# Local attention: five weight packs per layer instead of two, loaded after the scores, and another order at the stages' beginnings

## The edit

Each layer's weights become five packs: q, k, v, out (Wo) and mlp (W1, W2, columns), where there were two. Packs q, k and v of layer l are issued with items 4(l-1), 4(l-1)+1 and 4(l-1)+2, each after TensorE's scores of that item; out and mlp with item 4(l-1)+3, the first after the scores, the second after the shift of the item before. ScalarE and VectorE wait for the pack of their third alone. At a stage's beginning only the first third is split ahead of the first item's input, the others behind it; GpSimd's fills have another order; one of them (the zero column of `hT`) goes to VectorE; and TensorE waits for the fills only at its first scores.

```diff
@@ LOADS
-    "l0ffn": dict(first=(("l0ffn_qkv_1", "l0ffn_split_0"),), ...
+    "l0ffn": dict(first=(), ...
+for _l in range(1, DEPTH0):
+    for _t, _k in enumerate("qkv"):
+        LOADS["l0ffn"][NT * (_l - 1) + _t] = ((f"l0ffn_{_k}_{_l}", f"l0ffn_split_{_k}_{_l - 1}"),)
 for _l in range(2, DEPTH0):
-    LOADS["l0ffn"][NT * _l - 5] = ((f"l0ffn_qkv_{_l}", f"l0ffn_split_{_l - 1}"),)
-for _l in range(2, DEPTH0):
-    LOADS["l0ffn"][NT * _l - 1] = ((f"l0ffn_rest_{_l}", f"l0ffn_{_l - 2}"), *LOADS["l0ffn"].get(NT * _l - 1, ()))
+    LOADS["l0ffn"][NT * (_l - 1) + 3] = tuple((f"l0ffn_{_k}_{_l}", f"l0ffn_{_l - 2}") for _k in ("out", "mlp"))
@@ sync
-            for pack, over in LOADS[name].get(i, ()):
+            for done, (pack, over) in zip(("S", "shifted"), LOADS[name].get(i, ())):
+                sp.wait_ge(*PE.at(i if done == "S" else i - 1, done))
                 load(nc, C, sp, pack, over)
@@ pool
-        nc.gpsimd.memset(hT[:, :, 0:1].bitcast(F32), 0.0).then_inc(filled, 1)
+        tables(0)
+        nc.gpsimd.memset(least[:, :, :], 1e-24).then_inc(filled, 1)
         nc.gpsimd.tensor_copy(mask[:, :, :], mask_f).then_inc(filled, 1)
         nc.gpsimd.memset(kT[:, :, 0:WIN], 0.0).then_inc(filled, 1)
-        tables(0)
-        nc.gpsimd.memset(least[:, :, :], 1e-24).then_inc(filled, 1)
+        nc.gpsimd.memset(hid[:, :, HC - 1, :], 1.0).then_inc(filled, 1)
         nc.gpsimd.memset(vs[:, :, :], 0.0).then_inc(filled, 1)
-        nc.gpsimd.memset(hid[:, :, HC - 1, :], 1.0).then_inc(filled, 1)
@@ act
         def upper_part(l, x):
-            eng.wait_ge(*loaded(f"qkv_{l}"))
+            eng.wait_ge(*loaded(f"{LAYER_PACKS[x]}_{l}"))
...
-        for x in range(3):
-            upper_part(0, x)
-        eng.wait_ge(filled, FILLED)
+        upper_part(0, 0)
         for p in range(ITEMS + 3):
             if exists(p):
                 keep_input(p)
+            if p == 0:
+                upper_part(0, 1)
+                upper_part(0, 2)
@@ dve
-        for x in range(3):
-            lower_part(0, x)
-        eng.wait_ge(filled, FILLED)
+        nc.vector.memset(hT[64:P, :, 0:1].bitcast(F32), 0.0).then_inc(*V("pad"))
+        lower_part(0, 0)
...
+            if p == 0:
+                lower_part(0, 1)
+                lower_part(0, 2)
+                eng.wait_ge(filled, FILLED)
@@ pe
-        eng.wait_ge(filled, FILLED)
...
             if exists(p - 1):
+                if p == 1:
+                    eng.wait_ge(filled, FILLED)
                 scores(p - 1)
```

More of the change, by code:

```diff
@@ L89, in local_fields @@
     inner = heads * 64
-    return (("wqkv", 3 * inner),), (
-        ("wo", inner // P * D), ("w1", 2 * HID), ("w2", HC * D), ("cols", 2 + 2 * HC))
+    return ((("q", inner),), (("k", inner),), (("v", inner),), (("wo", inner // P * D),),
+            (("w1", 2 * HID), ("w2", HC * D), ("cols", 2 + 2 * HC)))
+LAYER_PACKS = ("q", "k", "v", "out", "mlp")
 PACKS = {
@@ L109 @@
     for _l in range(_depth):
-        PACKS[f"{_name}_qkv_{_l}"], PACKS[f"{_name}_rest_{_l}"] = local_fields(_heads)
+        for _k, _fields in zip(LAYER_PACKS, local_fields(_heads)):
+            PACKS[f"{_name}_{_k}_{_l}"] = _fields
 def width(pack):
     return sum(n for _, n in PACKS[pack])
[L120 to L127, removed]
+PLACE = {}
+def in_a_row(*packs):
+    at = 0
+    for pack in packs:
+        PLACE[pack] = at
+        at += width(pack)
+in_a_row(*(f"l0ffn_{k}_0" for k in LAYER_PACKS), "l0ffn_out_1", "l0ffn_mlp_1", "l0ffn")
+for _l in range(1, DEPTH0):
+    for _k in LAYER_PACKS:
+        PLACE[f"l0ffn_{_k}_{_l}"] = PLACE[f"l0ffn_{_k}_{_l % 2 if _k in ('out', 'mlp') else 0}"]
@@ L128 @@
+in_a_row(*(f"l1ffn_{k}_{l}" for l in range(DEPTH1) for k in LAYER_PACKS), "l1ffn")
+in_a_row("l2ffn", "l3attn", "l3ffn")
 WEIGHTS = max(PLACE[n] + width(n) for n in PLACE)
 LOADS = {
[L133 to L136, removed]
+    "start": (("l0attn", None), ("l0ffn", None), *((f"l0ffn_{k}_0", None) for k in LAYER_PACKS), ("l0ffn_out_1", None),
+              ("l0ffn_mlp_1", None)),
+    "l0ffn": dict(first=(), last=(("l1attn", "l0ffn_projected"), ("l1ffn", "l0ffn"),
+                                  *((f"l1ffn_{k}_{l}", "l0ffn") for l in range(DEPTH1) for k in LAYER_PACKS))),
@@ L713, in local_layers @@
     for l in range(DEPTH):
-        f = {n: C.part(f"{name}_{k}_{l}", n) for k in ("qkv", "rest") for n, _ in PACKS[f"{name}_{k}_{l}"]}
+        f = {n: C.part(f"{name}_{k}_{l}", n) for k in LAYER_PACKS for n, _ in PACKS[f"{name}_{k}_{l}"]}
         f["wo"] = f["wo"].rearrange("p (c n) -> p c n", c=CH)
@@ L740, in local_layers @@
     filled = nc.alloc_semaphore(f"{name}_filled")
-    FILLED = 6
+    FILLED = 5
     moved = [nc.alloc_semaphore(f"{name}_values_moved_{a}") for a in range(2)]
@@ L848, in upper_part @@
         def upper_part(l, x):
-            eng.wait_ge(*loaded(f"qkv_{l}"))
-            nc.scalar.activation(upper[:, l % 2, thirds(x)], layers[l]["wqkv"][:, thirds(x)], ACT.Copy).then_inc(*A(l, "upper", x))
+            eng.wait_ge(*loaded(f"{LAYER_PACKS[x]}_{l}"))
+            nc.scalar.activation(upper[:, l % 2, thirds(x)], layers[l][LAYER_PACKS[x]], ACT.Copy).then_inc(*A(l, "upper", x))
         def keep_input(i):
@@ L894, in keep_normed @@
             cols = layers[i // NT]["cols"]
+            if begins(i):
+                eng.wait_ge(*loaded(f"mlp_{i // NT}"))
             eng.wait_ge(*PE.at(i, "hnT"))
@@ L941, in lower_part @@
             eng.wait_ge(*A.at(l, "upper", x))
-            nc.vector.tensor_tensor(lower[:, l % 2, thirds(x)], layers[l]["wqkv"][:, thirds(x)],
+            nc.vector.tensor_tensor(lower[:, l % 2, thirds(x)], layers[l][LAYER_PACKS[x]],
                                     upper[:, l % 2, thirds(x)].bitcast(F32), ALU.subtract).then_inc(*V(l, "split", x))
@@ L1139, in mix_heads @@
             if begins(i):
-                eng.wait_ge(*loaded(f"rest_{i // NT}"))
+                eng.wait_ge(*loaded(f"out_{i // NT}"))
             eng.wait_ge(*A.at(i, "aoT"))
@@ L1227, in local_layers @@
         C.ends[f"{name}_{l}"] = V.at(NT * l + NT - 1, "y")
-        C.ends[f"{name}_split_{l}"] = V.at(l, "split", 2)
+        for x, n in enumerate(LAYER_PACKS[:3]):
+            C.ends[f"{name}_split_{n}_{l}"] = V.at(l, "split", x)
     C.ends[f"{name}_projected"] = PE.at(ITEMS - 1, "qkv", 2)
@@ L2278, in lay_out @@
             wqkv, qs, ks, wo, lg, lb, w1, b1, w2, b2 = (a[block + n][l] for n in names)
-            f[f"{name}_qkv_{l}"] = dict(wqkv=wqkv)
-            f[f"{name}_rest_{l}"] = dict(wo=by_chunk(wo), w1=w1, w2=by_chunk(np.concatenate([w2, b2[None]])), cols=columns(
+            for n, w in zip("qkv", np.split(wqkv, 3, 1)):
+                f[f"{name}_{n}_{l}"] = {n: w}
+            f[f"{name}_out_{l}"] = dict(wo=by_chunk(wo))
+            f[f"{name}_mlp_{l}"] = dict(w1=w1, w2=by_chunk(np.concatenate([w2, b2[None]])), cols=columns(
                 lg, lb, *chunks_of(b1[:HID]), *chunks_of(b1[HID:])))
```

## What the kernel has to compute

```python
def _layer(x, wqkv, qs, ksc, wo, lg, lb, w1, b1, w2, b2):
    h = shift_token(x)                  # half of the features come from the token before
    q, k, v = jnp.split(h @ wqkv, 3, axis=-1)
    q, k = l2norm(to_heads(q)) * qs, l2norm(to_heads(k)) * ksc
    q, k = rotary_xpos(q, k)
    x = x + local_attention(q, k, v) @ wo      # own window and the one before
    h = shift_token(x)
    h = layernorm(h) * lg + lb
    a, g = jnp.split(h @ w1 + b1, 2, axis=-1)
    x = x + (a * gelu(g)) @ w2 + b2
    return x
```

## Where the time went without the edit

| what | us |
|---|---|
| time, median of 3 (1184.0 to 1185.81) | 1185.56 |
| profiled execution, its own time | 1191.53 |
| span of its slowest core (8 cores: 1169.0 to 1189.7) | 1189.7 |
| TensorE busy | 922.2 (78%) |
| VectorE busy | 803.8 (68%) |
| ScalarE busy | 606.6 (51%) |
| GpSimd busy | 595.0 (50%) |

### Profiler output for the unedited kernel

How to read it: one execution, slowest core, us unless ns; L and a number is a source line. 1 busy time by engine, 2 the same in 40 slices (tenths; PEclk the granted TensorE clock), 3 DMA queues, 4 the chain that set the end, 5 groups by cost and what they waited for, 6 DMA issues and landing times. The chain is left out here.

```text
span 1189.7 us, 27506 instructions; the slowest of 8 cores (1169.0 to 1189.7 us)
## 1 busy us (share of the span) xinstructions
PE 922.2 (78%) x11457; PEld 734.5 (62%) x11457; DVE 803.8 (68%) x1637; ACT 606.6 (51%) x1376; POOL 595.0 (50%) x646
## 2 busy tenths in 40 slices
PE   6897658788788797987987699578978866867643
PEld 4675446677677676876876556456766655646532
DVE  3565368688688688687772454469844587588766
ACT  1543346677587676676774166348853511221131
POOL 2343167677677587576771045267731333466000
PEclk8899779899899899899996699869987987979875
DMA  7000101210300303111101300000124000000000
GB/s 246 2 1 1 53 14 38 73 33 21 116 27 24 118 20 107 36 38 56 33 21 59 144 1 1 1 14 19 24 79 175 1 0 1 1 1 1 1 0 9
DMA packets 9308, 47.78 MB, mean 40 GB/s; under 512 B 1312, under 2 KB 2336, under 8 KB 6752
## 3 DMA queue, kind: packets, MB, share of 16 engines
q1 hardware_dynamic: 9184, 46.02, 11.7%
HBM read 32.12 MB, written 0.26 MB: 27 GB/s over the span
## 5 line engine op out<-in xcount | busy, mean ns | idle before, releaser
L789 POOL TENSOR_TENSOR l0ffn_rotated<-l0ffn_rotated,l0ffn_r 128x1024 f32<-128x1024 f32 x48 | 113.8, 2370 | 56.9 <-DVE l0ffn_r L966 56.9
L1083 PE MATMUL ps<-l0ffn_wqkv_upper,l0ffn_hT 128*128 128x512 f32 x288 | 100.7, 432 | 27.1 <-DVE l0ffn_values L1000 12.0
L878 ACT ACTIVATE l0ffn_pr<-ps,l0ffn_negmax 128x64 f32<-128x64 f32 x384 | 81.1, 361 | 65.1 <-DVE l0ffn_negmax L987 65.1
L795 POOL TENSOR_TENSOR l0ffn_rotated<-l0ffn_rotated,l0ffn_rn 128x1024 f32<-128x1024 f32 x48 | 106.0, 2208 | 3.3
L1083 PEld LDWEIGHTS ps<-l0ffn_wqkv_upper,l0ffn_hT 128*128 128x128 f32 x288 | 51.5, 198 | 39.7 <-DVE l0ffn_values L1000 15.6
L1108 PE MATMUL ps<-l0ffn_kT,l0ffn_qT 64*32 64x64 f32 x3072 | 42.6, 233 | 38.9 <-issue 38.9
L1108 PEld LDWEIGHTS ps<-l0ffn_kT,l0ffn_qT 64*32 64x32 f32 x3072 | 35.0, 109 | 52.5 <-issue 52.5
L1143 PE MATMUL ps<-weights,l0ffn_aoT 128*128 128x128 f32 x384 | 61.1, 321 | 6.8 <-issue 5.6
L862 ACT ACTIVATE l0ffn_squares<-ps 128x1024 f32<-128x1024 f32 x48 | 49.1, 1022 | 32.0 <-PE ps L1083 32.0
L958 DVE TENSOR_TENSOR l0ffn_rotated<-ps,l0ffn_tables_scaled 128x1024 f32<-128x1024 f32 x48 | 58.4, 1217 | 9.6 <-ACT l0ffn_squares L862 8.8
L300 PE MATMUL ps<-ones,ident 128*128 128x128 f32 x288 | 45.7, 334 | 23.5 <-DVE bn_st L247 23.5
(11 more groups left out here) (478 smaller groups left out, 2826.8 us busy)
## 6 DMA issues: line engine op xcount, KB each, us to landing
weights<-in_l0ffn_qkv SPq DMA_DIRECT2D x6, 1536.0 KB, 11.9
l0ffn_values_shifted<-l0ffn_values SPq DMA_DIRECT2D x24, 384.0 KB, 3.5
weights<-in_l0ffn_rest SPq DMA_DIRECT2D x6, 1049.0 KB, 8.8
l0ffn_values_shifted<-l0ffn_values SPq DMA_DIRECT2D x18, 128.0 KB, 3.4
weights<-in_l2ffn SPq DMA_DIRECT2D x1, 2288.0 KB, 8.4
weights<-in_l3attn SPq DMA_DIRECT2D x1, 2209.0 KB, 13.3
l2attn_weights<-in_l2attn SPq DMA_DIRECT2D x1, 1990.0 KB, 9.0
l1ffn_values_shifted<-l1ffn_values SPq DMA_DIRECT2D x14, 128.0 KB, 2.3
```

The costliest lines, as they stand in the source:

```text
L789: nc.gpsimd.tensor_tensor(rq[:, i % 2, x], rq[:, i % 2, x], r2[:, x], ALU.add).then_inc(*G(i, "rot", x))
L795: nc.gpsimd.tensor_tensor(v, v, rn[:, i % 2, x].unsqueeze(2).to_broadcast([P, H, E]), ALU.mult).then_inc(*G(i, "unit", x))
L878: last = nc.scalar.activation(pr[:, g * SPAN:(g + 1) * SPAN], s[:, g * SPAN:(g + 1) * SPAN], ACT.Exp, bias=nm[:, i % 2, g:g + 1])
L1083: last = nc.tensor.matmul(C.bank((Q, K, VALUES)[x] + hf), hT[:, part, at:at + P], w[:, col:col + 512], start=(k == 0), stop=(k == 2))
```

## A guess before measuring

The prediction took a loop through TensorE, ScalarE and VectorE, about 19 us per period, to bound the sixteen-head local stage, with DMA mostly idle. Its sum was 1185.6 + 78 - 5 - 8 = 1250.6 us, predicted as 1250, range 1224 to 1275.

## On the chip

The kernel now needs 6.5% more time.

The changed kernel takes 1266.33 us (median of four runs, 1261.78 to 1267.89) against 1185.68 us (1184.0 to 1190.48) for the kernel before on the same chip: ratio 1.0652, 95% interval 1.0618 to 1.0686. It is slower, by some 80 us where 65 were forecast, and inside the range given. In some executions the cores of one die show a lower granted clock and a longer time; these are left out of every ratio, while a median is that of all runs of its set. The spans of the eight cores go from 1169.0–1189.7 us to 1246.7–1260.0 us, and the mean granted TensorE clock of a core from 0.879–0.893 to 0.856–0.866.

A forecast was written before the change was run, and what follows sets the result against it.

The forecast's parts named there:

- The main cause: Sixteen-head local stage: late-requested third, copied by ScalarE ahead of output copy and exponentials, puts a transfer on the loop 15 times.
- The wait per period: Local stage, scores' end to VectorE's addition: 4.5 us landing, two copies and mixing add about 5.2 us, 15 times, 78 us.
- TensorE's clock: Mixing products after the wait in the local stage: taken at about 2.2 us, with no term for a lower clock.
- Time given back in the following periods: Periods after the late ones: VectorE has little idle time elsewhere, so only some 5 us are subtracted.
- The beginnings: Starts of both local stages: first transposition about 5 us earlier, 3 us more for the second stage; 8 us subtracted.
- Loads behind the scores: TensorE's scores in the local stage: shorter issue gaps, counted only in the opposing case, with no term in the sum.
- The sign: Whole kernel: slower 0.94, within 0.2% 0.01, faster 0.05.
- The strongest other side: Local stage: ScalarE's wait hidden by slack, only earlier beginnings and shorter issue gaps count, about 1176 us; faster given 0.05.

## Review

### Why the prediction came out in its range, and where its sum was wrong

**The main cause.** The change asks for each third of the next layer's QKV weights only when TensorE's scores of the same period are done, while ScalarE's copy of that third stands ahead of its copy of the attention output and its exponentials. The transfer thus lies on the loop that sets the period, 15 times, and ScalarE idles 115.2 us for the thirds where it did not idle for them before. Two kernels show it: with every load issued one item earlier, else as changed, 1151.08 us where the change takes 1266.33; with loads as late as in the change but ScalarE's copy moved behind its exponentials, 1150.24 us. The late request costs 9.75% of the time before, 116 us.

**The wait per period: right in kind, a little short.** Forecast were 5.2 us in each of 15 periods, 78 us. The reckoning ran from the end of the scores over a landing in 4.5 us, ScalarE's two copies and the mixing to VectorE's addition, 8.8 us, against 3.55 us between the same two points in one period of the kernel before. Both ends were off. With TensorE's wait filled by extra products, so that its clock stays up, the way takes 8.05 us in the mean: ScalarE's copy begins 3.9 us after the scores, not 4.5. And the period taken for comparison was a slow one, in which TensorE stands 1.27 us amid the mixing with no visible reason: 2.02 us is usual, 2.37 the mean. The forecast left that gap out of the way after and kept it in the way before. Measured without the clock's part, the wait is 0.0749 of 1185.68 us over the kernel with earlier loads (1.0426 against 0.9677), 89 us or 5.9 us a period.

**TensorE's clock: missed.** The prediction took the mixing at about 2.2 us, as it was before. After 5.7 us without a product the granted clock was 0.50 for the next 6.7 us of work, and the mixing took 3.78 us. With 22 products in each wait, which give no other engine anything, the clock stayed at 1.00 in that period and rose from 0.88 to 0.98 over the stage, the mixing took 2.05 us, and the kernel took 1235.72 to 1241.11 us: 27 us of the loss are the clock.

**Time given back in the following periods: not seen.** Some 5 us of catching up were subtracted. The loss measured without the clock, 89 us, is no less than 15 times the 5.7 us by which the way from the scores to the addition grew, 86 us.

**The beginnings: right.** About 8 us were forecast for the earlier first item in both local stages. With the new beginnings alone the kernel took 1180.56 us (ratio 0.9908), 11 us less.

**Loads behind the scores: missed as a gain.** The prediction named the shorter gaps in the scores only in its case for the other side, and gave them no term in the sum. Before, loads of 1049 to 2585 KB ran into the scores: a gap of 4.58 us amid 128 products that waited for nothing visible, a granted clock of 0.54 in the 5 us after it, and 38.9 us of such gaps in all. The trace has a packet of the instruction queue landing 1.2 to 1.6 us before the end of each gap; in the five gaps of 3.9 us and more it starts only after TensorE has stopped. With small packs behind the scores the gaps are 18.9 us and the kernel takes 1151.08 us; the same small packs issued right after the values give 1175.45 us. So the place is worth 23 us, and place and size together 27 us against the kernel with the new beginnings alone.

**The sum.** In parts of 1185.68 us: beginnings -11, loads behind the scores -27, the wait +89, the clock +27; together +77 after rounding, which is the ratio 1.0652 (the two medians are 81 us apart). The forecast was +78 - 5 - 8 = +65. The clock left out and the gain left out are equally large and cancel: that the number came so near is luck in this part. The wait was worth 89 us where 78 - 5 = 73 were forecast. The sign and the main term were read rightly; two terms of 27 us were not there.

The strongest other side named, about 1176 us with the wait hidden, turned out to be a real kernel once ScalarE's copy was moved, and a better one than it said: 1150.24 us.

### What to carry to other kernels

When a load is moved behind some work, look in program order for who reads it: a load whose reader stands in the same period, ahead of work that the loop waits for, is on the loop. Either asking an item earlier or a reader behind that work takes it off; here each was worth 116 us. To the wait itself add what TensorE's clock loses after it. When the price of a period is read from one row of the kernel before, see first whether that period is a usual one. And a large transfer beside TensorE's densest stretch of small products went with a price of its own here, to be read from the `issue` gaps in that group: a load can be placed behind that stretch, if it is asked for early enough.

### What the runs showed of the hardware that was not expected

- After 5.7 us without a product TensorE worked 6.7 us and more at half the clock (granted 0.50). Over 15 such waits that raised their price from 89 to 116 us, by some 30%.
- 22 bf16 products of 512 columns in each wait kept the granted clock at 1.00 in the period looked at, at 0.98 over the stage, and made the kernel 27 us faster than without them.
- TensorE stood still amid products that depend on nothing new, and the timing points to instructions that came late: in all 22 such gaps of the scores before the change a 16384-byte packet of the instruction queue landed 1.2 to 1.6 us before the end of the gap.
- A load of 1536 KB shortly before the scores went with a gap of 4.6 us, 1049 and 1536 KB in a row with up to 6.2 us, 512 and 537 KB in a row with up to 3.6 us, and a single 512 KB pack with up to 2.2 us. Behind the scores, gaps beside the small packs were up to 1.5 us; the one of 2.7 us came 6 us after the 1158 KB load for the next stage.
